# Attention by one neighbour and a quantised feed-forward on eight cores: the join in two halves, and five smaller moves in the queues

## The chip, the cores and the metric

One Trainium2 chip, eight cores. Each core computes 256 rows of the output (two tiles of 128 rows); two cores share one batch entry. The cores don't talk to each other. The metric is the device time in microseconds of the slowest core.

## The reference

```python
def reference(x, ctx, W0, a_self0, a_neigh0, b0, W1, a_self1, a_neigh1, b1, ffW1, ffW2):
    adj = layernorm(x)                                   # [4, 512, 512]
    def gat(h, adj, W, a_self, a_neigh, b):
        feat = einsum('nf,hfo->hno', h, W)
        e = (feat.a_self)[:, :, None] + (feat.a_neigh)[:, None, :]
        e = leaky_relu(e, 0.2) - 1e10 * (1 - adj)
        out = einsum('hnm,hmo->hno', softmax(e), feat) + b
        return elu(concat_heads(out))
    x = x + gat(gat(ctx, adj, W0, ..., b0), adj, W1, ..., b1)
    h = silu(bitlinear(layernorm(x), ffW1))              # 512 -> 2048
    return x + bitlinear(h, ffW2)                        # 2048 -> 512
def bitlinear(x, w):                                     # activations to 8 bits per row,
    return act_quant(x) @ weight_quant(w).T              # weights to -1, 0, 1 by mean |w|
```

The mask term is so large that the softmax puts all weight on the neighbour with the largest entry of its row of x. The kernel uses this ("one neighbour"), proves on the chip that it holds (the verdict), and has a general path that it branches to otherwise; that path does not run here.

## The kernel before, in words

Five engine programs, written out by hand, each a straight list of calls; semaphores join them. What sets the order on an engine is the order of the calls at the end of its program, and nothing else.

- **Transfers (sync_program, L560).** SP's queue issues everything but the bias of layer two, in this order: the four tiles of x (x_in 0 to 3), the packed context (packed_in), w0, the first two blocks of the feed-forward's W1 (ff_in[0][0] and [1]), the two halves of w1, then the other seven blocks of W1 (up to ff_in[0][8]) and nine of W2. No issue waits for work until the stores of the result: tile 0 whole, tile 1 in two halves (L579 to L584), all from SP.
- **Head.** VectorE finds the largest entry of each row of a tile (largest, L961), ScalarE makes the mask of all that is not it (mark_not_top, L829). TensorE transposes the masks of tiles 0 and 1 (turn_rows, L679), VectorE evicts them as the first hop (first_hop, L965). VectorE's order is largest 0, first_hop 0, largest 1, 2, 3, first_hop 1. TensorE then multiplies all four masks with the first hop in one accumulation of sixteen matmuls (join_hops, L685), which selects the neighbour of the neighbour. ScalarE and VectorE evict two blocks each (both_hops, L833 and L970).
- **Attention.** The selected context (select_ctx, L696; copy_yT, L871), layer one (gat_first, L703), its ELU (exp_first on ScalarE, L875; elu_first on VectorE, L981), layer two (bias_second, L709, a product with two rows that starts the accumulation, then gat_second, L713), its ELU (exp_second, L879; elu_second, L988), the sum with x (add_attention, L993), centring, and the rounding of x to 8 bits (centre, round_x, L997 to L1010). Tile 0 goes first; tile 1's part from add_attention on comes after the rounding of W1.
- **Weights.** Nine pieces of W1 are summed in magnitude as they land, ScalarE and VectorE sharing them (sum_pieces, L857 and L974, shares in SUMS, L502). TensorE adds the sums over the partitions (weight_total, L733), VectorE turns the total into a scale (weight_scale, L1012), and both round the pieces (round_pieces, L864; round_piece, L1026) and VectorE clips them (clip_block, L1029). W2 goes the same way later.
- **Hidden layer.** Four blocks of 512 columns for each tile (hidden, L747), silu over two blocks at a time with the per-row factor xdq of x (silus, L894). GpSimd makes that factor: x_rstd (L634), then x_dequant (L640). Before these GpSimd's list has row_distances (L590, for the verdict), which waits for the first rounding of x (L661).
- **h.** The largest value of h per row (hidden_max, scale_h, L1043 to L1052), rounding (round_h): tile 0 whole on GpSimd, tile 1's left half on GpSimd (L647) and right half on VectorE (L1054). TensorE transposes (turn_h, L760), ScalarE evicts (copy_hT, L902), TensorE projects with W2 (project, L769), VectorE writes the result (result, L1060).
- **Fills.** keep_clock (L674) issues matmuls on zeros into a bank that nobody reads, to keep TensorE at work. ScalarE's table of functions is switched once, from Exp to Silu, by warm(ACT.Silu) (L827, called at L935).

## Time and profile before

| | |
|---|---|
| median of 3 timed runs | 65.52 us (65.46 to 65.87) |
| the profiled execution's own time | 65.51 us |
| its span on the slowest core, core 0 | 63.6 us |
| spans of cores 1 to 7 | 62.1, 61.9, 63.3, 61.5, 63.2, 61.3, 63.2 us |
| busy on core 0 | TensorE 80%, VectorE 72%, ScalarE 67%, GpSimd 30% |
| moved on core 0 | 11.64 MB |

The span runs from the first to the last instruction; the time holds about 1.9 us more. A row of the timeline merges neighbouring instructions of one line: its first number is the start of the first, the second the time to the end of the last, xN their number; in brackets stands how long the engine was idle before it and what ended that. PE is TensorE, DVE VectorE, ACT ScalarE, POOL GpSimd, SPq and ACTq the queues in which transfers are issued. The granted clock is a share of TensorE's 2.4 GHz.

### The profile page before, as it was taken

What the parts mean: (1) busy time and instruction counts of PE and PEld (TensorE: products, weight loads), DVE (VectorE), ACT (ScalarE), POOL (GpSimd) and SP (SyncE); (2) the same over time, 40 slices, a digit from 0 to 9 for tenths busy, and PEclk for the clock granted to TensorE, in tenths of its full rate; (3) what the DMA queues carried; (4) which work ended last, traced back from release to release, by engine and by line L of the source; (5) the groups of instructions that cost most, each with busy time, mean ns of one, the idle gap of its engine ahead of it and who ended that gap; (6) DMA issues with size and microseconds to landing.
All of it is one profiled execution on the core that took longest, in us unless ns stands there. A gap on an engine that the chain in (4) does not pass through costs nothing.

```text
span 63.6 us, 814 instructions; the slowest of 8 cores (61.3 to 63.6 us)
## 1 busy us (share of the span) xinstructions
PE 50.6 (80%) x228; PEld 23.6 (37%) x228; DVE 45.6 (72%) x97; ACT 42.9 (67%) x75; POOL 18.9 (30%) x39
## 2 busy tenths in 40 slices
PE   0799679999799999965748876799999979999200
PEld 0234135765654234323222422344564714334000
DVE  3240870059789989993999999999797987993700
ACT  1731296067899799279999099976999999950000
POOL 4200033000130000288989800269048500600000
PEclk9999996579999999999999999999999999999975
DMA  0795989999999999999999820000000000000361
GB/s 0 185 254 124 309 303 355 304 355 332 304 360 317 331 342 344 355 309 345 340 332 359 314 76 0 0 0 0 0 0 0 0 0 10 0 0 0 108 213 34
DMA packets 4186, 11.64 MB, mean 183 GB/s; under 512 B 465, under 2 KB 721, under 8 KB 4178
## 3 DMA queue, kind: packets, MB, share of 16 engines
q1 hardware_dynamic: 4176, 11.55, 56.5%
q8 instruction: 3, 0.05, 0.3%
q14 instruction: 5, 0.04, 0.3%
q10 hardware_dynamic: 2, 0.00, 0.0%
HBM read 11.02 MB, written 0.52 MB: 181 GB/s over the span
## 4 chain that ended last, share of the span: by engine, by line
PE 38%; ACT 21%; POOL 14%; DVE 13%; issue 7%; DVEq 1%; ACTq 0%; POOLq 0%
PE bank_pair L677 7%; ACT w2q L861 7%; PE bank_pair L756 6%; PE bank L717 6%; PE bank_pair L691 5%; ACT hidden L899 5%; PE bank L778 4%; ACT hqT L905 3%; PE bank L700 3%; PE bank_pair L707 3%; POOL x_dequant L644 3%; ACT w2q L868 3%; POOL far L605 2%; DVE w2q L1023 2%; POOL x_rstd L638 2%
## 5 line engine op out<-in xcount | busy, mean ns | idle before, releaser
L978 DVE TENSOR_REDUCE w_sums<-ff_raw 128x1 f32<-128x1024 f32 (+1 forms) x9 | 9.6, 1090 | 0.0
L756 PE MATMUL bank_pair<-w1q,xqT 128*128 128x512 bf16 x32 | 7.6, 379 | 2.3 <-issue 1.7
L677 PE MATMUL bank_pair<-clock_fill 128*128 128x512 bf16 x22 | 7.6, 497 | 2.1 <-DVE clock_fill L1099 2.1
L677 PE MATMUL bank<-clock_fill 128*128 128x512 bf16 x34 | 8.5, 379 | 0.0
L778 PE MATMUL bank<-w2q,hqT 128*128 128x512 bf16 x32 | 7.8, 380 | 0.5 <-DVE w2q L1040 0.3
L717 PE MATMUL bank<-w,hT 128*128 128x512 f32 x16 | 7.4, 603 | 0.0
L899 ACT ACTIVATE hidden<-bank_pair,x_dequant 128x1024 f32<-128x1024 f32 x4 | 4.4, 1114 | 2.6 <-POOL x_dequant L644 2.0
L861 ACT ACTIVATE w2q<-ff_raw 128x1024 bf16<-128x1024 f32 (+1 forms) x6 | 5.9, 978 | 0.0
L756 PEld LDWEIGHTS bank_pair<-w1q,xqT 128*128 128x128 bf16 x32 | 2.8, 97 | 7.0 <-issue 3.1
L831 ACT ACTIVATE not_largest<-x_rows,top 128x512 f16<-128x512 f32 x4 | 2.7, 714 | 4.0 <-DVE top L963 4.0
L1045 DVE TENSOR_REDUCE h_block_max<-hidden 128x1 f32<-128x1024 f32 x4 | 4.9, 1213 | 0.4 <-ACT hidden L899 0.4
L778 PEld LDWEIGHTS bank<-w2q,hqT 128*128 128x128 bf16 x32 | 2.9, 97 | 5.1 <-DVE w2q L1040 2.1
L677 PEld LDWEIGHTS bank_pair<-clock_fill 128*128 128x128 bf16 x22 | 2.4, 124 | 5.7 <-issue 3.0
L650 POOL TENSOR_SCALAR h_rounded<-hidden,h_absmax 128x2048 f16<-128x2048 f32 (+1 forms) x2 | 3.7, 1826 | 2.9 <-DVE h_absmax L1052 2.9
L677 PEld LDWEIGHTS bank<-clock_fill 128*128 128x128 bf16 x34 | 3.2, 100 | 3.4 <-issue 0.6
L868 ACT ACTIVATE w2q<-ff_raw,w_scale 128x1024 int16<-128x1024 f32 x4 | 4.5, 1150 | 0.0
L717 PEld LDWEIGHTS bank<-w,hT 128*128 128x128 f32 x16 | 2.9, 189 | 4.0 <-issue 3.9
L868 ACT ACTIVATE w1q<-ff_raw,w_scale 128x1024 int16<-128x1024 f32 x4 | 4.3, 1132 | 0.0
L1040 DVE TENSOR_SCALAR w2q<-w2q 128x1024 bf16<-128x1024 int16 (+1 forms) x9 | 3.4, 396 | 0.8 <-ACT w2q L868 0.7
L905 ACT ACTIVATE hqT<-bank_pair 128x1024 bf16<-128x1024 f16 x4 | 4.0, 1014 | 0.0
L972 DVE TENSOR_SCALAR both_hops<-bank_pair 128x256 f32<-128x256 f32 x2 | 0.8, 420 | 4.3 <-PE bank_pair L691 4.3
L595 POOL TENSOR_SCALAR far<-top 128x1 f32<-128x1 f32 x4 | 1.1, 297 | 8.6 <-DVE x_rounded L1010 8.6
(107 smaller groups left out, 91.2 us busy)
## 6 DMA issues: line engine op xcount, KB each, us to landing
ff_raw<-in_ff SPq DMA_DIRECT2D x14, 512.0 KB, 15.7
x_rows<-in_x SPq DMA_DIRECT2D x4, 256.0 KB, 4.3
w<-in_w SPq DMA_DIRECT2D x2, 512.0 KB, 10.3
ff_raw<-in_ff SPq DMA_DIRECT2D x4, 256.0 KB, 16.0
ctx_b_a<-in_ctx SPq DMA_DIRECT2D x1, 266.0 KB, 6.2
w<-in_w SPq DMA_DIRECT2D x1, 256.0 KB, 6.8
out<-result SPq DMA_DIRECT2D x1, 256.0 KB, 2.7
out<-result SPq DMA_DIRECT2D x2, 128.0 KB, 2.7
```

The lines of the kernel that those rows point to most:

```text
L650: nc.gpsimd.tensor_scalar(h16[:, t, 0:width], hid[:, t, 0:width], ham[:, t, 2:3], ROUND16, ALU.mult, ALU.add).then_inc(hq, 1)
L677: nc.tensor.matmul(unused[:, 0:D], fill[:, 0:P], fill[:], start=True, stop=True)
L717: last = nc.tensor.matmul(ps_g[t][:], hT[:, c, t * P:(t + 1) * P], w1[:, c, :], start=False, stop=(c == KD - 1))
L756: last = nc.tensor.matmul(ps_1[f], xqT[:, t, kc, :], w1q[:, f, kc, :], start=(kc == 0), stop=(kc == KD - 1))
L778: last = nc.tensor.matmul(ps_out[t][:], hqT[:, t, kc, :], w2q[:, kc, :], start=(n == 0), stop=(kc == sum(PROJECT[-1]) - 1))
L861: nc.scalar.activation(halves(wq, i, first, count), halves(raw, i, first, count), ACT.Abs, accum_out=wsums[:, i, n:n + 1]).then_inc(summed ...
L868: nc.scalar.activation(piece(wint, i, j), piece(raw, i, j), ACT.Copy, scale=wscale[:, i:i + 1]).then_inc(rounded[i]["act"], 2)
L899: nc.scalar.activation(hid[:, t, first * D:(first + count) * D], pair[first // 2][:, at:at + count * D], ACT.Silu, scale=xdq[:, t:t + 1]). ...
L905: nc.scalar.activation(hqT[:, t, h:h + HK].rearrange("p c n -> p (c n)"), ps_h[t][:, h * P:(h + HK) * P], ACT.Copy, bias=-ROUND16).then_in ...
L978: nc.vector.tensor_reduce(wsums[:, i, n:n + 1], halves(raw, i, first, count), AX.X, ALU.add, apply_absolute_value=True).then_inc(summed[i] ...
L1040: nc.vector.tensor_scalar(halves(wq, 1, first, count), halves(wint, 1, first, count), -1.0, 1.0, ALU.max, ALU.min).then_inc(wq_done[1], 1)
L1045: link.add(nc.vector.tensor_reduce(hmx[:, t, n:n + 1], hid[:, t, first * D:(first + count) * D], AX.X, ALU.max, apply_absolute_value=True))
```

## The change

- **TensorE:** the join runs as tiles 0 and 1, then bias_second(0) and two fills, then tiles 2 and 3. The first fills are eight for nine; tile 1's mask is transposed straight behind tile 0's, ahead of three fills; the waits for x_in go. Ahead of weight_total(0) it waits for the seventh block of W1 (ff_in[0][6]) and runs four more fills.
- **VectorE:** largest 1 comes ahead of first_hop 0, first_hop 1 ahead of largest 2 and 3. sum_pieces(0, 3) moves behind round_x(0). It makes tile 0's factor (first_dequant) between the rounding of W1's pieces 3 and the first clip, and no longer rounds half of tile 1's h.
- **ScalarE:** the small squares, copy_yT and two squares of x change places; square_w1(1) comes behind exp_second(0); the table switch comes ahead of sum_pieces(0, 7), and copy_xT(0) behind it. The right half of tile 1's result is stored from ScalarE's queue.
- **GpSimd:** x_rstd(0) comes ahead of row_distances, which no longer waits for x's rounding; x_dequant makes tile 1's factor alone; round_h takes tile 1 whole.

```diff
--- before.py
+++ after.py
@@ -531,12 +531,12 @@
     top_done, not_top, turned, first_hop_set, hop_mm = (one(n) for n in (
         "top_done", "not_top", "turned", "first_hop", "hop_mm"))
     ct_act, ct_dve = one("ct_act"), one("ct_dve")
-    y_mm, yT_cp, h0_mm, e0, h0_done, g1_mm, e1, x2_done, xc_done, xsq_done, xstep, xdq_set = (one(n) for n in (
-        "y_mm", "yT_cp", "h0_mm", "e0", "h0_done", "g1_mm", "e1", "x2_done", "xc_done", "xsq_done", "xstep", "xdq_set"))
+    y_mm, yT_cp, h0_mm, e0, h0_done, g1_mm, e1, x2_done, xc_done, xsq_done, xstep, xrs_set, xdq_set = (one(n) for n in (
+        "y_mm", "yT_cp", "h0_mm", "e0", "h0_done", "g1_mm", "e1", "x2_done", "xc_done", "xsq_done", "xstep", "xrs_set", "xdq_set"))
     xq, xT, xqT_ready, hq = (one(n) for n in ("xq", "xT", "xqT", "hq"))
     h_dequantised = one("h_dequantised")
     f1, silu, hscale = each("f1_"), each("silu"), each("hscale")
-    hTt, hqT_ready, hq_right = one("hTt"), one("hqT"), one("hq_right")
+    hTt, hqT_ready = one("hTt"), one("hqT")
     f2, outr, stored = (each(n) for n in ("f2_", "outr", "stored"))
     sq_done, norm_sq, norm_row_set, v_in, v_mm, v_set, factors_set = (one(n) for n in (
         "sq_done", "norm_sq", "norm_row", "v_in", "v_mm", "v_set", "factors"))
@@ -578,10 +578,8 @@
             load(1, j)
         sp.wait_ge(outr[0], 1)
         sp.dma_start(out_v[:, 0, :], res[:, 0, :]).then_inc(stored[0], 16)
-        for n in range(2):
-            part = slice(n * D // 2, (n + 1) * D // 2)
-            sp.wait_ge(outr[1], n + 1)
-            sp.dma_start(out_v[:, 1, part], res[:, 1, part]).then_inc(stored[1], 16)
+        sp.wait_ge(outr[1], 1)
+        sp.dma_start(out_v[:, 1, 0:D // 2], res[:, 1, 0:D // 2]).then_inc(stored[1], 16)
         sp.wait_ge(verdict_ready, 1)
 
     def gpsimd_program(pool):
@@ -635,19 +633,18 @@
             s = slice(t, t + 1)
             pool.wait_ge(xsq_done, t + 1)
             link(nc.gpsimd.tensor_scalar(xve[:, s], xss[:, s], 1.0 / D, EPS * D * D, ALU.mult, ALU.add))
-            link(nc.gpsimd.tensor_tensor(xrs[:, s], xve[:, s], nhalf[:, 0:1], ALU.pow))
-
-        def x_dequant(t):
-            s = slice(t, t + 1)
-            pool.wait_ge(scaled[0], 1)
-            pool.wait_ge(xstep, t + 1)
-            nc.gpsimd.tensor_scalar(xdq[:, s], xan[:, s], xrs[:, s], wdeq[:, 0:1], ALU.mult,
+            nc.gpsimd.tensor_tensor(xrs[:, s], xve[:, s], nhalf[:, 0:1], ALU.pow).then_inc(xrs_set, 1)
+
+        def x_dequant():
+            pool.wait_ge(xrs_set, OT)
+            pool.wait_ge(xdq_set, 1)
+            pool.wait_ge(xstep, OT)
+            nc.gpsimd.tensor_scalar(xdq[:, 1:2], xan[:, 1:2], xrs[:, 1:2], wdeq[:, 0:1], ALU.mult,
                                     ALU.mult).then_inc(xdq_set, 1)
 
         def round_h(t):
             pool.wait_ge(hscale[t], 1)
-            width = FF // 2 if t else FF
-            nc.gpsimd.tensor_scalar(h16[:, t, 0:width], hid[:, t, 0:width], ham[:, t, 2:3], ROUND16,
+            nc.gpsimd.tensor_scalar(h16[:, t, :], hid[:, t, :], ham[:, t, 2:3], ROUND16,
                                     ALU.mult, ALU.add).then_inc(hq, 1)
 
         for i in (ident16, ident):
@@ -658,12 +655,10 @@
         link(nc.gpsimd.memset(phalf[:], 0.5))
         square_ctx()
         farthest_context()
-        pool.wait_ge(xq, 1)
+        x_rstd(0)
         row_distances()
-        x_rstd(0)
-        x_dequant(0)
         x_rstd(1)
-        x_dequant(1)
+        x_dequant()
         round_h(0)
         round_h(1)
         spread_factors()
@@ -682,8 +677,8 @@
                 last = nc.tensor.transpose(ps_s[t][:, c * P:(c + 1) * P], S[:, t, c * P:(c + 1) * P], ident16[:])
             last.then_inc(turned, 1)
 
-        def join_hops():
-            for r in range(RT):
+        def join_hops(rows):
+            for r in rows:
                 pe.wait_ge(not_top, r + 1)
                 if r == 0:
                     pe.wait_ge(first_hop_set, OT)
@@ -759,8 +754,6 @@
 
         def turn_h(t):
             pe.wait_ge(hq, t + 1)
-            if t:
-                pe.wait_ge(hq_right, 1)
             pe.wait_ge(silu[1], 2 * t + 2)
             for k in range(KF):
                 last = nc.tensor.transpose(ps_h[t][:, k * P:(k + 1) * P], h16[:, t, k * P:(k + 1) * P], ident16[:])
@@ -782,15 +775,14 @@
 
         pe.wait_ge(cols_set, 1)
         pe.wait_ge(ident_set, 1)
-        keep_clock(9, quarter[3])
+        keep_clock(8, quarter[3])
         turn_rows(0)
-        pe.wait_ge(x_in[1], 16)
+        turn_rows(1)
         keep_clock(3, quarter[3])
-        turn_rows(1)
+        join_hops(range(0, 2))
         bias_second(0)
-        pe.wait_ge(x_in[RT - 1], 16)
-        keep_clock(2, quarter[3])
-        join_hops()
+        keep_clock(2, single[0])
+        join_hops(range(2, RT))
         select_ctx()
         gat_first()
         keep_clock(2, single[0])
@@ -799,6 +791,8 @@
         gat_second(1, range(KD))
         keep_clock(4, single[0])
         turn_x(0)
+        pe.wait_ge(ff_in[0][6], 16)
+        keep_clock(4, single[1])
         weight_total(0)
         keep_clock(8, quarter[3])
         hidden(0, range(0, FC))
@@ -910,29 +904,29 @@
         warm(ACT.Exp)
         for t in range(RT):
             mark_not_top(t)
-        square_small(N_B0, 0, KD)
-        square_small(N_A, KD, 4 * D // P)
         squares(0)
         both_hops(0)
         both_hops(2)
+        square_small(N_B0, 0, KD)
+        square_small(N_A, KD, 4 * D // P)
         squares(1)
+        copy_yT()
         squares(2)
-        copy_yT()
-        squares(3)
         for c in range(KD):
             exp_first(c)
+        squares(3)
         square_w0()
         square_w1(0)
+        exp_second(0)
         square_w1(1)
-        exp_second(0)
         sum_pieces(0, 4)
         sum_pieces(0, 5)
         square_x2(0)
         exp_second(1)
-        copy_xT(0)
-        sum_pieces(0, 7)
         act.wait_ge(warmed, 1)
         warm(ACT.Silu)
+        sum_pieces(0, 7)
+        copy_xT(0)
         round_pieces(0, range(NP))
         silus(0, 0, 2)
         silus(0, 2, 2)
@@ -953,6 +947,8 @@
         copy_hT(1, range(1, 2))
         round_pieces(1, range(3, NP))
         act.wait_ge(warmed, 2)
+        act.wait_ge(outr[1], 2)
+        act.dma_start(out_v[:, 1, D // 2:], res[:, 1, D // 2:]).then_inc(stored[1], 16)
         act.wait_ge(verdict_ready, 1)
 
     def vector_program(dve):
@@ -1009,6 +1005,11 @@
             link(nc.vector.reciprocal(xA[:, s], xan[:, s]))
             nc.vector.tensor_scalar(q16[:, t, :], xc[:, t, :], xA[:, s], ROUND16, ALU.mult, ALU.add).then_inc(xq, 1)
 
+        def first_dequant():
+            dve.wait_ge(xrs_set, 1)
+            nc.vector.tensor_scalar(xdq[:, 0:1], xan[:, 0:1], xrs[:, 0:1], wdeq[:, 0:1], ALU.mult,
+                                    ALU.mult).then_inc(xdq_set, 1)
+
         def weight_scale(i):
             dve.wait_ge(wtotal[i], 1)
             link(nc.vector.tensor_reduce(wsum[:, i:i + 1], ps_total[:, V_TOTAL[i]:V_TOTAL[i] + len(SUMS[i])], AX.X,
@@ -1051,12 +1052,6 @@
             link(nc.vector.tensor_scalar(ham[:, t, 1:2], ham[:, t, 0:1], QMIN_SCALE, 1.0 / QMAX, ALU.max, ALU.mult))
             nc.vector.reciprocal(ham[:, t, 2:3], ham[:, t, 1:2]).then_inc(hscale[t], 1)
 
-        def round_h(t):
-
-            dve.wait_ge(hscale[t], 1)
-            nc.vector.tensor_scalar(h16[:, t, FF // 2:], hid[:, t, FF // 2:], ham[:, t, 2:3], ROUND16,
-                                    ALU.mult, ALU.add).then_inc(hq_right, 1)
-
         def result(t, left, right):
             dve.wait_ge(f2[t], 1)
             dve.wait_ge(h_dequantised, 1)
@@ -1098,11 +1093,11 @@
         nc.vector.memset(neg_one[:], -1.0)
         nc.vector.memset(fill[:], 0.0).then_inc(cols_set, 1)
         largest(0)
+        largest(1)
         first_hop(0)
-        largest(1)
+        first_hop(1)
         largest(2)
         largest(3)
-        first_hop(1)
         both_hops(1)
         both_hops(3)
         sum_pieces(0, 0)
@@ -1112,17 +1107,18 @@
         for c in range(KD):
             elu_first(c)
         sum_pieces(0, 2)
-        sum_pieces(0, 3)
         elu_second(0)
         add_attention(0)
         centre(0)
         round_x(0)
+        sum_pieces(0, 3)
         sum_pieces(0, 6)
         sum_pieces(0, 8)
         elu_second(1)
         weight_scale(0)
         round_piece(0, 1)
         round_piece(0, 3)
+        first_dequant()
         clip_block(0)
         round_piece(0, 4)
         clip_block(1)
@@ -1140,7 +1136,6 @@
         hidden_max(1, 0, 0, 2)
         hidden_max(1, 1, 2, 2)
         scale_h(1, 2)
-        round_h(1)
         sum_pieces(1, 8)
         closest()
         weight_scale(1)
@@ -1184,7 +1179,7 @@
 
             proved = nc.values_load(verdict[0:1, 0:1], min_val=0, max_val=1)
             nc.sync.wait_ge(stored[0], 16)
-            nc.sync.wait_ge(stored[1], 32)
+            nc.scalar.wait_ge(stored[1], 32)
         for engine in engines:
             engine.br_ne(proved, 0, on_true="attention_proved", on_false="attention_general").branch_hint(ahead[engine.engine])
         with nc.body("attention_general"):
```

## Rows read from the trace of the kernel before

**Rows 1.** The cores' spans and mean granted clock.

```profile
core 0: 63.6 us, clock 0.955
...
core 4: 61.5 us, clock 0.983
```

**Rows 2.** The page, part 2: granted TensorE clock in 40 slices, core 0.

```profile
PEclk9999996579999999999999999999999999999975
```

**Rows 3.** Timelines of core 0's engines, head: start us, us, engine, line, work, [idle before].

```profile
3.52 0.69 DVE L963 MAX8 top<-x_rows 128x8 f32<-128x512 f32 x1 [1.51 <-DMA x_rows<-in_x]
...
6.55 0.42 DVE L967 TENSOR_SCALAR first_hop<-bank 128x512 f16<-128x512 f16 x1 [2.33 <-PE bank L682]
...
6.89 1.87 DVE L963 MAX8 top<-x_rows 128x8 f32<-128x512 f32 x3
...
10.27 3.52 PE L691 MATMUL bank_pair<-first_hop,not_largest 128*128 128x256 f16 x16
...
22.30 0.69 ACT L881 ACTIVATE elu_exp_second<-bank,neg_one 128x512 f32<-128x512 f32 x1 [0.39 <-PE bank L717]
```

**Rows 4.** Timeline of core 2, the same columns.

```profile
8.68 0.69 DVE L963 MAX8 top<-x_rows 128x8 f32<-128x512 f32 x1 [0.36 <-DMA x_rows<-in_x]
...
10.21 1.91 PE L691 MATMUL bank_pair<-first_hop,not_largest 128*128 128x256 f16 x16
...
14.56 1.22 DVE L978 TENSOR_REDUCE w_sums<-ff_raw 128x1 f32<-128x1024 f32 x1 [0.52 <-DMA ff_raw<-in_ff]
...
20.95 0.69 ACT L881 ACTIVATE elu_exp_second<-bank,neg_one 128x512 f32<-128x512 f32 x1 [0.50 <-PE bank L717]
```

**Rows 5.** Timeline of core 4, the same columns.

```profile
13.53 1.22 DVE L978 TENSOR_REDUCE w_sums<-ff_raw 128x1 f32<-128x1024 f32 x1 [0.49 <-DMA ff_raw<-in_ff]
...
20.06 0.69 ACT L881 ACTIVATE elu_exp_second<-bank,neg_one 128x512 f32<-128x512 f32 x1 [0.39 <-PE bank L717]
...
24.79 0.67 ACT L881 ACTIVATE elu_exp_second<-bank,neg_one 128x512 f32<-128x512 f32 x1
...
27.34 0.36 PE L737 MATMUL bank<-w_sums,ones 128*128 128x9 f32 x2 [1.56 <-DVE w_sums L978]
```

**Rows 6.** Timelines of core 0's engines, around the total of W1.

```profile
28.56 0.62 ACT L861 ACTIVATE w1q<-ff_raw 128x512 bf16<-128x512 f32 x1
...
29.29 1.28 ACT L827 ACT_TABLE_LOAD   x1
...
29.32 0.39 PE L737 MATMUL bank<-w_sums,ones 128*128 128x9 f32 x2 [1.30 <-ACT w1q L861]
...
30.03 0.15 DVE L1016 TENSOR_SCALAR w_dequant<-w_sum 128x1 f32<-128x1 f32 x1
```

**Rows 7.** Timelines of core 0's engines, from the hidden layer to the second transpose.

```profile
35.24 1.89 PE L756 MATMUL bank_pair<-w1q,xqT 128*128 128x512 bf16 x8 [0.27 <-issue]
...
36.48 2.12 ACT L899 ACTIVATE hidden<-bank_pair,x_dequant 128x1024 f32<-128x1024 f32 x2 [1.53 <-POOL x_dequant L644]
...
34.65 1.74 POOL L644 TENSOR_SCALAR x_dequant<-x_step,x_rstd,w_dequant 128x1 f32<-128x1 f32 x1
...
41.75 0.34 POOL L644 TENSOR_SCALAR x_dequant<-x_step,x_rstd,w_dequant 128x1 f32<-128x1 f32 x1
...
42.56 1.98 POOL L650 TENSOR_SCALAR h_rounded<-hidden,h_absmax 128x2048 f16<-128x2048 f32 x1 [0.47 <-DVE h_absmax L1052]
...
46.97 1.68 POOL L650 TENSOR_SCALAR h_rounded<-hidden,h_absmax 128x1024 f16<-128x1024 f32 x1 [2.43 <-DVE h_absmax L1052]
...
51.52 1.02 ACT L905 ACTIVATE hqT<-bank_pair 128x1024 bf16<-128x1024 f16 x1
```

**Rows 8.** Timelines of core 0's engines and queues, stores, and ScalarE's one issue.

```profile
58.44 1.74 DVE L1063 SCALAR_TENSOR_TENSOR result<-bank,h_absmax,x_after_attention 128x512 f32<-128x512 f32 x3 [1.08 <-PE bank L778]
...
59.82 1.44 SPq L584 DMA_DIRECT2D out<-result  x2
...
0.81 0.53 ACTq L908 DMA_DIRECT2D ones_over_b<-in_b  x1
```

## Prediction

> **What bounds the kernel now.** I read the spans of the cores first, then the page's clock line, then the timelines of cores 0, 2 and 4, engine by engine. The spans fall into two groups: cores 0, 3, 5 and 7 take 63.2 to 63.6 us, the others 61.3 to 62.1 [rows 1]. The time is that of the slowest, 65.51 us for a span of 63.6, so 1.9 us lie around the span. The median of the timed runs is 65.52, the same, so sums made against the profile hold for it.
>
> What parts the groups is TensorE's clock in the join of the two hops. On core 0 the granted clock falls near 10.1 us to 0.5, the lower level (1.2 of 2.4 GHz), and comes back near 13.5 [rows 2]; before the fall TensorE had waited about 1.1 us for tile 1's mask and then run the bias product. The sixteen matmuls of the join take 3.52 us there [rows 3] and 1.91 on core 2, which kept the clock [rows 4]. Core 0 is late by this.
>
> The cores that kept it wait for something else. VectorE's queue holds the second sum of W1's magnitudes ahead of the first ELU, and on cores 2 and 4 this sum waits for its transfer, to 14.56 and 13.53 us [rows 4, 5]. Both groups then meet in one chain: the first Exp of layer two (20.95 and 20.06 on cores 2 and 4, 22.30 on core 0 [rows 3 to 5]), the second one 4.7 us after it, the last ScalarE sum, the product that totals W1 (T below; 29.32 on core 0, 27.34 on core 4 [rows 5, 6]), and from T all cores need the same: 63.6 - 29.3 = 34.3 and 61.5 - 27.3 = 34.2 us. So I work out where T comes to lie, and what changes behind it.
>
> **Part 1, the head (join in halves, tile 1's top and mask ahead, one fill less).** Before, VectorE looks for tile 1's top at 6.89, only behind the first hop of tile 0 at 6.55 [rows 3]. Now it can come straight behind tile 0's top, 3.52 + 0.69 = 4.2. When x's second tile lands no row tells; by 6.89 it had, without a wait. I take 4.5 (tiles are issued half a microsecond apart), so top and mask (0.69 and 0.72) are ready at 5.9. TensorE has turned both tiles by 6.4, the three fills run to 7.1, and VectorE's two evictions (0.42 each) end by 6.9. Half the join then takes 1.91 / 2 = 0.96 us at the full clock, to 8.1; the bias product 1.1 to 9.2 and two fills 0.45 to 9.65. Tile 3's mask needs its transfer (core 2: the top began at 8.68 [rows 4]), 0.69 and 0.72 us: at most 10.1. So the join ends between 10.6 and, where the clock rises late or a tile lands late, 11.5, instead of 13.8 on core 0 and 12.1 on core 2. The gap of 1.1 us that stood before the fall of the clock is gone, so I take the clock as kept; the bounds for the join are its two durations.
>
> On core 0, where TensorE's path decided, the first Exp of layer two (S) came 8.5 us behind the join's end (13.8 to 22.30 [rows 3]), so this path would now allow it at 19.1 to 20.0. **Here the gain is cut off.** No transfer is issued earlier: SP's queue waits for nothing that moves. The ELUs still stand behind VectorE's second sum, which can't start before its data is there (D, 13.5 to 14.6 us), and S follows D by 6.39 on core 2 and 6.53 on core 4 [rows 4, 5]. I take S = D + 6.5: 20.05 to 21.05, against 22.30 on core 0, and no earlier than before on cores 2 and 4.
>
> **Part 2, from S to T.** VectorE gets its third sum behind the rounding of x, so the second ELU need not wait for it; that saves 0.2 us on core 4, but on VectorE alone: its last sum ends by S + 7.2. ScalarE's order is what counts. One square of layer two's weights (1024 columns, like a sum, some 1.1 us) moves behind the first Exp, into the stretch where ScalarE waited for W1's blocks; its two sums and the square of x end near S + 4.8. So the second Exp stays at S + 4.7, to S + 4.8 (core 4: 20.06 to 24.79). But now the table load comes ahead of the last sum instead of behind it: Exp 0.68 (as the first, 0.69), load 1.28, its one-element activation some 0.1, and 0.76 from the last sum's start to the product (28.56 to 29.32 [rows 6]). T = S + 4.75 + 2.82 = S + 7.6 = D + 14.1. The four more fills of TensorE end at about S + 6.8 and are covered by this wait; without that cover each costs 0.22. For D = 13.55, T is 27.65: 1.7 earlier than core 0's, but 0.3 later than core 4's. For core 2 (D = 14.56) T is 28.6, against 29.3 on the slowest core of before. So the cores draw together, and the slowest is that with the latest landing.
>
> The Trainium skill, page "ScalarE: Activation LUTs", section "What ACT_TABLE_LOAD costs", puts a switch to another set at the load plus a drain of about 1.38 us, some 2.66 us in all. This trace shows the load at 29.29, right behind the sum before it, and before it no gap [rows 6], so the trace does not agree, and the sum above goes by the row; with the drain T would be 1.3 us later, as in rival 3.
>
> **Part 3, from T to the last silu.** VectorE paces this stretch without a pause. It now makes tile 0's factor: one more 128x1 operation of 0.15 us [rows 6], 0.17 with its gap; it waits for GpSimd's root, which is ready near S + 7 while the factor is wanted at T + 2.6, so no wait is added. GpSimd's row distances (six microseconds) now run behind the first root and end near T + 5, long before they are read. The first silu of tile 0 waited on GpSimd's factor to 36.48, T + 7.16 [rows 7]; now it can go as soon as two blocks are done, T + 5.9. But the second silu needs the last block: the products of the last eight matmuls ran 35.24 to 37.13 [rows 7], T + 7.8, plus 0.17 and the usual 0.1: T + 8.1 against T + 8.2. So of 1.3 us gained, 0.1 is passed on. ScalarE's weight rounding starts 0.3 earlier with the table out of the way; VectorE hides that.
>
> **Part 4, rounding of tile 1's h.** VectorE loses 0.76 us, but then only waits for W2's total, which ScalarE's sums set: nothing gained. GpSimd gets 2048 columns for 1024. Bounds: 1.98 us, tile 0's whole rounding, and twice the 1.68 of the half beside VectorE's own rounding, 3.4 [rows 7]. I take 2.0, since VectorE runs the same kind of sums beside it as beside tile 0's. It starts at 46.97 (old times) and ends at 49 to 50.4; the transposes take 1.06, and ScalarE copies them at 51.52: even the upper end is just covered. Beyond it each microsecond counts.
>
> **Part 5, the last store.** The result's last part was ready at 60.18 (58.44 + 1.74), but SP's two issues ran 59.82 to 61.26, one behind the other [rows 8]. From ScalarE's queue, which is idle, the second takes 0.53, the price of its only issue [rows 8]: to about 60.75, so 0.5 us are saved. The bounds are 0 (the two transfers hinder each other) and 0.64.
>
> **Sum.** T + 34.2 - 0.1 - 0.5 = T + 33.6. Core 2's landing gives 28.55 + 33.6 = 62.15, the others 61.2; with 1.9 around it 64.0 and 63.1. With one late core among eight I forecast **63.9 us**, 2.5% less; own range 63.2 to 64.6.
>
> **Rivals.**
> 1. The clock falls anyway, within the second half of the join or the product behind it. For: between the halves stands the same bias product, and only two fills. Against: the fills and eight matmuls now lie where the 1.1 us gap was. A half-clock stretch of 3.4 us costs at most 1.7 of matmul time; TensorE's path is 1.0 or more ahead of the sums', so 0.4 to 0.7 are left: 64.4.
> 2. A later block of W1: D differs by 1.0 us between three cores of one execution. If the slowest core's is another 0.9 later, everything is: 64.9. Against: such a core would already have shown a span near 62.8.
> 3. The table switch costs more where it now stands, directly behind an Exp: up to a second 1.28, T = D + 15.4, 65.1 us. Against: the load row of before. The drain that the Trainium skill names in "ScalarE: Activation LUTs" would be such a cost.
> 4. **Slower:** GpSimd's whole-tile rounding of tile 1 becomes the bound. It decides from 3.4 us on. GpSimd stretches when VectorE rounds beside it: its 128x1 factor took 1.74 us at 34.65 and 0.34 at 41.75 [rows 7]. If the rounding is late enough to meet VectorE's rounding of W2 and takes three times 1.98, 5.9, the second half of the projection moves by 2.5: 66.4 us. Against: VectorE rounds W2 only once W2's total is there, which is after GpSimd's 49. The Trainium skill speaks for it: "SBUF — State Buffer", section "SBUF: two separate sides", says that VectorE and GpSimd share one port pair under an exclusive lock, the loser waiting for the whole instruction. The two factor rows agree with that, but it wants VectorE in such an operation, and until that total it has sums and operations on single rows.
>
> **How the numbers follow.** Forecast 0.66, rival 1 0.14, rival 2 0.09, rival 3 0.06, rival 4 0.05. About 1% (0.65 us) is what a measurement of this kernel can tell from no change, so faster means below 64.86 and slower above 66.2. The forecast and rival 1 lie below 64.86 but for 0.03, half of rival 2 does and a third of rival 3: 0.84. Above 66.2 lies rival 4 but for 0.01: 0.04. The rest, 0.12, is within 1%. Below 63.0 even the cores with the earliest landing would have to gain more than their sum gives; the range ends at 65.1, where rival 3 lies: 63.0 to 65.1.
>
> **What would show it.** Right: a clock of 1.0 on all cores from 8 to 15 us; the join in two groups of eight, 0.9 to 1.0 us each; the second sum of VectorE waiting for its transfer on every core and the first Exp of layer two 6.5 later; the total 7.5 to 7.7 behind the first Exp of layer two; core spans within about 1 us, 61 to 62; VectorE as releaser of the first silu, TensorE of the second; GpSimd's second rounding near 2.0 us; the last issue on ScalarE's queue. Wrong: a core that falls to 0.5 and is slowest; ELUs that wait for ScalarE, with no wait of the sums ahead of them (then the head's gain is not cut off and the time is nearer 63); a load that takes over 1.5 us; TensorE's second turning of h released by GpSimd later than 50.

## The result, and the profile after

The changed kernel takes 64.59 us (median of 4 runs, 64.51 to 68.39), the kernel before beside it on the same chip 65.69 (65.46 to 65.99). The ratio is 0.986, with an interval of 0.983 to 0.989: 1.4% faster, where 2.5% were forecast (63.9 us). The time lies in the range; one term of the sum fell the other way. Some executions of every kernel come out slow, by a die at a lower granted clock or by single cores that are held up: medians and ranges hold them too, ratios leave them out, and where too few others remain there is no ratio. The profiled execution took 64.64 us for a span of 62.73, so 1.9 us lie around the span as before.

The cores' spans, the answer to [rows 1]:

```profile
core 0: 62.3 us, clock 1.000
...
core 2: 62.1 us, clock 0.988
...
core 4: 61.9 us, clock 0.993
core 5: 62.7 us, clock 0.988
...
core 7: 62.7 us, clock 0.977
```

The page's clock line and its share of transfers, of core 7 (62.68 us, core 5 took 62.73); the first answers to [rows 2]:

```profile
PEclk9999999999999999999999999999999999999955
DMA  0594999999999999999999960000000000000540
```

The two groups of cores are gone: 61.9 to 62.7 us instead of 61.3 to 63.6. The 0.5 in the middle of the head is gone as well, on all eight cores; a 0.5 shows only behind the last matmul.

The timeline of core 5, head (columns as in [rows 3]):

```profile
4.34 0.69 DVE L959 MAX8 top<-x_rows 128x8 f32<-128x512 f32 x1 [2.33 <-DMA x_rows<-in_x]
...
5.77 0.69 DVE L959 MAX8 top<-x_rows 128x8 f32<-128x512 f32 x1 [0.73 <-DMA x_rows<-in_x]
...
8.28 1.03 PE L686 MATMUL bank_pair<-first_hop,not_largest 128*128 128x256 f16 x8
9.24 1.12 PE L706 MATMUL bank<-ones_over_b,ones 2*128 2x512 f32 x2
...
10.74 1.04 PE L686 MATMUL bank_pair<-first_hop,not_largest 128*128 128x256 f16 x8
```

The join is two groups of eight at 1.03 and 1.04 us, the price of the higher level of the clock: [rows 4] had 1.91 for sixteen. Before, on core 0, it was 3.52 [rows 3].

Core 2, VectorE's second sum of W1 and a later ScalarE sum, and core 4, the second sum and the first Exp of layer two; they answer to [rows 4] and [rows 5]:

```profile
13.18 1.22 DVE L974 TENSOR_REDUCE w_sums<-ff_raw 128x1 f32<-128x1024 f32 x1 [0.28 <-DMA ff_raw<-in_ff]
...
23.23 1.06 ACT L855 ACTIVATE w1q<-ff_raw 128x1024 bf16<-128x1024 f32 x1 [0.45 <-DMA ff_raw<-in_ff]
```

```profile
13.87 1.22 DVE L974 TENSOR_REDUCE w_sums<-ff_raw 128x1 f32<-128x1024 f32 x1 [0.48 <-DMA ff_raw<-in_ff]
...
20.41 0.69 ACT L875 ACTIVATE elu_exp_second<-bank,neg_one 128x512 f32<-128x512 f32 x1 [0.81 <-PE bank L712]
```

The sum waits for its transfer on both. On core 2 a ScalarE sum waits for its own block as well, later on: this is new, and it makes the total on this core late (S at 19.57, T at 27.75, 8.18 apart).

Core 0, from the second Exp of layer two to tile 0's second silu, the answer to [rows 6] and [rows 7]:

```profile
24.95 0.69 ACT L875 ACTIVATE elu_exp_second<-bank,neg_one 128x512 f32<-128x512 f32 x1 [0.27 <-PE bank L712]
25.66 1.28 ACT L821 ACT_TABLE_LOAD   x1
26.95 0.20 ACT L821 ACTIVATE table_input<-table_input 1x1 f32<-1x1 f32 x1
27.06 0.61 ACT L855 ACTIVATE w1q<-ff_raw 128x512 bf16<-128x512 f32 x1
...
27.82 0.39 PE L732 MATMUL bank<-w_sums,ones 128*128 128x9 f32 x2 [0.96 <-ACT w1q L855]
...
33.68 1.12 ACT L893 ACTIVATE hidden<-bank_pair,x_dequant 128x1024 f32<-128x1024 f32 x1 [0.45 <-PE bank_pair L751]
...
35.81 1.11 ACT L893 ACTIVATE hidden<-bank_pair,x_dequant 128x1024 f32<-128x1024 f32 x1 [1.01 <-PE bank_pair L751]
```

Each line begins where the one before ends, up to the product L732: Exp, load, one element, last sum. Both silus of tile 0 are released by TensorE; before, the first one waited for GpSimd's factor [rows 7].

Core 5, GpSimd's two roundings of h and the end, the answer to [rows 7] and [rows 8]:

```profile
41.71 1.97 POOL L647 TENSOR_SCALAR h_rounded<-hidden,h_absmax 128x2048 f16<-128x2048 f32 x1 [0.69 <-DVE h_absmax L1053]
...
45.87 1.97 POOL L647 TENSOR_SCALAR h_rounded<-hidden,h_absmax 128x2048 f16<-128x2048 f32 x1 [2.19 <-DVE h_absmax L1053]
...
57.35 1.74 DVE L1058 SCALAR_TENSOR_TENSOR result<-bank,h_absmax,x_after_attention 128x512 f32<-128x512 f32 x3 [1.08 <-PE bank L771]
58.13 0.35 SPq L580 DMA_DIRECT2D out<-result  x1
58.73 0.57 SPq L582 DMA_DIRECT2D out<-result  x1
59.18 0.39 ACTq L951 DMA_DIRECT2D out<-result  x1
```

The last issue ends at 59.57, 0.48 behind the result's last write (59.09); before it was 1.08 behind. The forecast of the issue held. But the span goes on to 62.73. The view of the transfers shows why; its last column is the time from issue to landing:

```profile
q14 instruction: 4, 0.03, 0.3%
...
out<-result SPq DMA_DIRECT2D x1, 128.0 KB, 2.0
out<-result ACTq DMA_DIRECT2D x1, 128.0 KB, 3.5
```

Before, both halves took 2.7 us in the median. I call the time from the result's last write to the end of the span the **tail**. Over the eight cores it was 3.03 to 3.46 before, mean 3.26; it is 3.26 to 4.21 now, mean 3.70.

The slowest core in three pieces (T is the start of the product that totals W1):

```
                     T       T to last write    tail    span
before, core 0      29.32        30.86          3.46    63.64
forecast            28.55        T to end 33.6          62.15
after, core 5       28.40        30.69          3.64    62.73
```

The first two pieces came as forecast, the first of them by two misses that cancel (part 2 below). The tail was to be 0.5 shorter and is 0.2 longer on the slowest core, 0.44 on the mean.

**Theory A.** Two words on what the trace holds there. The stores of tile 1 count on one semaphore; each half adds 16, one from each transfer engine. Thirty of the 32 had come 2.0 to 2.6 us behind the result's last write on most cores in both kernels; the last one came at 2.9 to 3.3 before and at 3.2 to 4.1 after. And VectorE has nothing left behind the result but its branch, so it branches at once, 0.18 us ahead of the last write's end, and 1.0 to 1.6 us behind this end an instruction fetch of 8,192 bytes runs, a single packet. It took 0.31 to 0.94 us before and 0.60 to 1.73 after. So the fetch would stand ahead of one transfer engine's share of both stores; on which engine a packet ran these traces don't show. The Trainium skill, page "DMA: Bandwidth & Descriptors", section "Why a DMA increments its semaphore by 16 and not by 1", says that the engines finish independently and that only the full 16 means that all has landed; the landings here agree, 30 against 32. **Rival:** ScalarE's queue is itself slower to land.

### The profile page after: what moved, and what is told of

It reads as the page before. It is cut to its first block, busy times and chain, and to the rows that moved or that the text cites. A ratio compares the mean times of both kernels' runs of the same rounds, so it can differ in the third digit from the quotient of the medians.

```text
span 62.7 us, 816 instructions; the slowest of 8 cores (61.9 to 62.7 us)
## 1 busy us (share of the span) xinstructions
PE 49.2 (79%) x231; PEld 22.5 (36%) x231; DVE 45.3 (72%) x97; ACT 42.9 (69%) x75; POOL 20.6 (33%) x38
## 4 chain that ended last, share of the span: by engine, by line
PE 33%; ACT 22%; DMA 16%; issue 8%; DVE 8%; SPq 5%; DVEq 1%; ACTq 0%
DMA ff_raw<-in_ff 16%; PE bank_pair L751 12%; PE bank L712 12%; ACT w2q L855 7%; PE bank L771 4%; ACT hidden L893 4%; ACT hqT L899 3%; PE bank_pair L672 3%; SPq L567 3%; ACT w2q L862 3%; DVE w2q L1024 2%; ACT L821 2%; PE bank L706 2%; DVE w_sums L974 1%; ACT elu_exp_second L875 1%
## 5 line engine op out<-in xcount | busy, mean ns | idle before, releaser
L672 PE MATMUL bank<-clock_fill 128*128 128x512 bf16 x40 | 10.1, 379 | 0.0
L672 PE MATMUL bank_pair<-clock_fill 128*128 128x512 bf16 x19 | 6.1, 475 | 2.1 <-DVE clock_fill L1094 2.1
L672 PEld LDWEIGHTS bank<-clock_fill 128*128 128x128 bf16 x40 | 3.7, 100 | 4.3 <-issue 1.3
L647 POOL TENSOR_SCALAR h_rounded<-hidden,h_absmax 128x2048 f16<-128x2048 f32 x2 | 3.9, 1970 | 2.9 <-DVE h_absmax L1053 2.9
L959 DVE MAX8 top<-x_rows 128x8 f32<-128x512 f32 x4 | 2.8, 692 | 2.8 <-DMA x_rows<-in_x 2.8
L603 POOL TENSOR_SCALAR far<-far 128x1 f32<-128x1 f32 x1 | 4.4, 4431 | 0.1
L635 POOL TENSOR_SCALAR x_var_eps<-x_centred_sumsq 128x1 f32<-128x1 f32 x2 | 0.4, 190 | 11.8 <-ACT squares L881 11.8
```

The costliest lines, as they stand in the source:

```text
L603: link(nc.gpsimd.tensor_scalar(far[:, 0, 0:1], far[:, 1, 0:1], far[:, 1, 1:2], far[:, 1, 2:3], ALU.min, ALU.min))
L647: nc.gpsimd.tensor_scalar(h16[:, t, :], hid[:, t, :], ham[:, t, 2:3], ROUND16, ALU.mult, ALU.add).then_inc(hq, 1)
L672: nc.tensor.matmul(unused[:, 0:D], fill[:, 0:P], fill[:], start=True, stop=True)
```

## The experiments

Each was timed beside the kernel before; its median there was 65.98 us for experiments 1 to 4, 65.98 for 5 to 8 and 65.39 for 9 to 12, the last four on another chip than the others. Diffs are against the changed kernel, where not said otherwise.

**1. VectorE waits for the stores.**

```diff
             nc.scalar.wait_ge(stored[1], 32)
+            nc.vector.wait_ge(stored[1], 32)
```

> The changed kernel, with one wait more: VectorE waits for tile 1's stores to have landed before it branches. Theory A (the tail is long because the fetch of instructions that follows VectorE's early branch sits on one of the 16 transfer engines while the stores want it): the last landing follows the result's last write by 2.5 to 2.8 us on every core instead of 3.3 to 4.2, the fetch row of queue 14 in that stretch is gone, and the time falls by 0.8 to 1.2 us against the changed kernel, to 63.3 to 63.8 (3% under the kernel before). Rival B (it is the second queue itself that is slow): the distance stays at 3.3 to 4.2 and the time near 64.6.

Measured: 63.77 us, ratio 0.967 (0.959 to 0.975), below the changed kernel by 1.3% in the medians and by 1.9% in the ratios. The tail is 2.20 to 2.58 on all cores, mean 2.41, even shorter than expected. From the view of its transfers (core 0, where the changed kernel had 3.6 for ScalarE's half):

```profile
q14 instruction: 3, 0.02, 0.1%
...
out<-result SPq DMA_DIRECT2D x1, 128.0 KB, 2.4
out<-result ACTq DMA_DIRECT2D x1, 128.0 KB, 2.2
```

One packet less on the instruction queue, and ScalarE's half lands 2.2 us behind its issue. The fetch now begins 3.3 us or more behind the last write, when all has landed. VectorE's early branch, with its fetch, is the cause of the long tail, and the rival falls: the queue is the same here. That the fetch stands in the way on one transfer engine is how I read it; no run shows the engine.

**2. The right half stored by SP again.**

```diff
-        sp.wait_ge(outr[1], 1)
-        sp.dma_start(out_v[:, 1, 0:D // 2], res[:, 1, 0:D // 2]).then_inc(stored[1], 16)
+        for n in range(2):
+            part = slice(n * D // 2, (n + 1) * D // 2)
+            sp.wait_ge(outr[1], n + 1)
+            sp.dma_start(out_v[:, 1, part], res[:, 1, part]).then_inc(stored[1], 16)
...
-        act.wait_ge(outr[1], 2)
-        act.dma_start(out_v[:, 1, D // 2:], res[:, 1, D // 2:]).then_inc(stored[1], 16)
```

> The changed kernel with tile 1's right half stored from SP's queue again, as before. Theory A, with ScalarE's queue making it worse: result's last write to the end of the span 3.0 to 3.5 us again, as in the kernel before, and 0.2 to 0.6 us faster than the changed kernel: 64.1 to 64.4. Rival (my forecast: ScalarE's queue saves 0.5): 0.5 us slower than the changed kernel, 65.1.

Measured: 65.23 us (64.07 to 66.54), no ratio. In the profiled execution three cores had late W1 blocks (T at 29.1 to 29.5 on cores 0 to 2, 27.2 to 27.6 on the others), so the time says nothing. Its tails do: 3.27 to 4.67, where 3.0 to 3.5 were expected. A long tail needs no store on ScalarE's queue, and nothing here says that this queue makes it worse.

**3. The table load behind the sum.**

```diff
-        act.wait_ge(warmed, 1)
-        warm(ACT.Silu)
-        sum_pieces(0, 7)
         copy_xT(0)
+        sum_pieces(0, 7)
+        act.wait_ge(warmed, 1)
+        warm(ACT.Silu)
```

> The changed kernel with the table switch behind the last sum again, and the copy of x ahead of that sum. If the load ahead of the sum costs its 1.4 us on the path to W1's total, the total comes at the first Exp of layer two + 6.8 to 7.2, then set by VectorE's last sum or the copy, instead of + 7.6: 0.4 to 0.7 earlier on every core, and the time 0.2 to 0.6 below the changed kernel. Rival (VectorE's last sum sets the total anyway): no difference, and 0.3 us lost on ScalarE's first rounding, hidden by VectorE.

Measured: 64.01 us, ratio 0.972 (0.964 to 0.979). T comes 7.29 behind the first Exp of layer two (S) on five cores, instead of 7.55 at best, and from T to the last write it takes 30.68 as before the edit. So the load's place ahead of the sum costs 0.26 us, less than the 0.4 to 0.7 expected. The median is 0.58 below the changed kernel's; what the other 0.3 is stays open. On ScalarE alone it is 0.53: from the second Exp to the last sum 2.11 us (core 0 above), and 1.58 in the order of before; half of that is hidden, as VectorE's own last sum now ends late (the row in experiment 9).

**4. The head as before.**

```diff
-        keep_clock(8, quarter[3])
+        keep_clock(9, quarter[3])
         turn_rows(0)
+        pe.wait_ge(x_in[1], 16)
+        keep_clock(3, quarter[3])
         turn_rows(1)
-        keep_clock(3, quarter[3])
-        join_hops(range(0, 2))
         bias_second(0)
-        keep_clock(2, single[0])
-        join_hops(range(2, RT))
+        pe.wait_ge(x_in[RT - 1], 16)
+        keep_clock(2, quarter[3])
+        join_hops(range(RT))
```

(and VectorE's order of tops and hops.)

> The changed kernel with the head as before: join in one piece, tile 1's top behind tile 0's first hop, nine fills. If the head gives all of the gain through the clock, about half of the cores fall to 0.5 in the join, their first Exp of layer two comes near 22.2 and the total at 22.2 + 7.6 = 29.8: time 66.0 to 66.6, 0.5 to 1 us above the kernel before. Rival (the other parts give something by themselves): between 65.0 and 65.7.

Measured: 66.43 us (65.60 to 66.75). The clock falls in the join on cores 2, 3, 5 and 7, S is at 22.2 to 22.5 there and T at 29.7 to 30.0, S + 7.55. The time alone settles little (65.60 to 66.75 us, beside a median of 65.98), the trace does: without the head the rest of the change gains nothing. From S to T it takes 0.52 us more than before (7.55 for 7.03), and behind T 0.16 less.

**5. The head alone,** put into the kernel before.

> The kernel before with the head alone (tops, masks, join in halves, one fill less); the rest as before. Theory A (the head gives more than the whole gain, the rest takes some back): the clock is kept on all cores, the first Exp of layer two starts at 19.6 to 20.5 as in the changed kernel, the W1 total (T) comes 7.03 behind it as before (26.7 to 27.6), the result's last write 30.85 behind T, the tail from there to the end of the span 3.0 to 3.5: the median lies at 63.2 to 64.2, up to 0.8 below the changed kernel. Rival B (the other edits carry part of the gain): 64.6 or more.

Measured: 64.95 us, ratio 0.984 (0.977 to 0.990), the same gain as the whole change. Theory A held for T: 26.74 to 27.48 on seven cores (the eighth had a late block and a fall of its clock at 18.8). It missed in the tail, 3.67 to 4.16 on cores 2 to 7 for 3.0 to 3.5, with both stores on SP's queue and no other edit of the change. And it missed in the time, by 0.75 above its upper end. The tail is a part of that: with it the slowest of the seven comes to 62.3 + 1.9 = 64.2, and with a tail of 3.5 it would be 0.6 less. The 0.75 from there to the median stay open. So the lengthening of the tail came with the head, which touches nothing there.

**6. ScalarE's store alone,** put into the kernel before.

> The kernel before with one edit: the right half of tile 1's result is stored from ScalarE's queue, which also takes the last wait. Theory A (the step of the forecast that failed is the tail: the transfer engine that fetches VectorE's instructions behind its branch also has a share of the stores, and the second queue does not get around it): the tail stays at 3.0 to 3.5 or grows to 4.2, the median is 0 to 0.5 above the kernel before. Rival B (the prediction's Part 5): the tail shrinks by 0.5, the median too. The clock's fall on some cores is as before.

Measured: 66.39 us, ratio 1.006 (1.000 to 1.013): no gain. Tails 3.24 or less on six cores, but 4.00 and 3.53 on cores 4 and 5. Those two had fallen behind together: their last writes are at 60.39 and 60.26, while in the other three pairs one core is 1.4 to 2.1 us later than the other.

This and experiment 5 gave **a sharper theory:** the fetch is long when the neighbour's end falls on the same moment. Each core's times count from its own first instruction; that the two cores of a pair start together is assumed, no trace shows it. I sorted the 64 cores of the eight kernels without VectorE's wait that stand above and in experiment 8 (before and after among them) by the distance of the last writes within the pairs 0 and 1, 2 and 3, 4 and 5, 6 and 7:

```
distance in the pair   cores   mean tail (from, to)    mean fetch (from, to)
0.8 us or less          44     3.81 (3.05 to 4.67)     1.19 (0.35 to 1.99)
over 1.2 us             20     3.18 (2.88 to 3.46)     0.62 (0.31 to 0.94)
```

Of the 20 cores far apart none is over 3.46, and four kernels (experiments 2, 4, 5 and 6) have cores in both rows. Without experiments 2, 4 and 5, whose profiled executions were the least even, the means are 3.74 (26 cores) and 3.19 (14). On all 64 the span ends 1.09 to 1.87 us behind the end of the fetch, 1.44 on the mean, so a long fetch goes with a long tail core by core. Before, all four pairs were 1.2 to 2.0 us apart, since the clock fell on one core of each; after, all are within 0.44. The Trainium skill says in "HBM Reference", section "Specifications (TRN2)", that the two cores of a pair share one memory domain's bandwidth. The sorting agrees with such a pair, but no run here shows which part they meet in.

**7. VectorE's wait in the kernel before.**

> The kernel before with one wait more: VectorE waits for tile 1's stores ahead of its branch. Theory A (the instruction fetch behind VectorE's branch holds the last landings in the kernel before too): the tail falls from a mean of 3.26 us to some 2.5, the median by 0.6 to 0.8. Rival B (the fetch matters only beside a store from ScalarE's queue): no change, within 0.2.

Measured: 65.90 us, ratio 0.992 (0.982 to 1.003): the 0.6 to 0.8 us less that were expected don't show in the time, which is inconclusive, since the number of cores whose clock falls varies. The tail fell from 3.26 to 2.59 on the mean, as theory A said.

**8. VectorE's second sum behind the first ELUs.**

```diff
-        sum_pieces(0, 1)
         ctx_norms()
...
             elu_first(c)
+        sum_pieces(0, 1)
         sum_pieces(0, 2)
```

> The changed kernel with VectorE's second sum of W1 (and the context's norms) behind the first ELUs instead of ahead of them for the sum. Theory A (the join's end and the sum's transfer bind within 0.4 us of each other): the first Exp of layer two comes 8.99 behind the last matmul of the join's start on every core, 0 to 0.4 earlier than now on cores 1, 2, 3, 6 and 7 and not on 0, 4, 5; the median is within 0.3 of the changed kernel. Rival B (the prediction's Part 1: the transfer alone holds the ELUs, and TensorE's path would allow 1 us more): the first Exp is earlier by 0.5 to 1.0 on all cores, and so is the median. Rival C: the sum moved behind makes the last sum late and the total 0.3 to 0.5 later.

Measured: 65.37 us, ratio 0.988 (0.979 to 0.996), no better than the changed kernel (its median is 0.78 above, where at most 0.3 was expected). S comes 8.99 behind the join's last matmul on seven cores: TensorE's path decides, at 19.3 to 20.4 there. But T follows S by 7.55 to 8.31, and lies at 27.2 to 28.0, 0.2 earlier than now on the mean. What a core wins at S it waits for again at ScalarE's sums, core 5:

```profile
22.09 1.06 ACT L855 ACTIVATE w1q<-ff_raw 128x1024 bf16<-128x1024 f32 x1 [0.71 <-DMA ff_raw<-in_ff]
```

**9. Both gains together:** VectorE's wait, and the table load behind the sum.

> The changed kernel with two edits: VectorE waits for tile 1's stores ahead of its branch, and the Silu table load stands behind the last ScalarE sum again. Theory A (the two gains are separate: the tail 2.2 to 2.6 us instead of 3.70 on average, T 7.29 instead of 7.55 behind the first Exp of layer two): core spans 60.2 to 61.5, a median of 63.0 to 63.6, faster than before, than the changed kernel and than either edit alone. Rival B (the table's place only changes which sum is late, as on the cores where VectorE's last sum waits): 63.7 or more, no better than the wait alone.

Measured: 63.19 us (62.95 to 63.36), ratio 0.966 (0.961 to 0.971): faster than both kernels. Over experiment 1 alone (0.967) the ratio shows no gain; that the table's place adds to it is read from T. Its slowest core against the others:

```profile
core 0: 60.3 us, clock 1.000
core 1: 60.9 us, clock 1.000
...
core 5: 60.1 us, clock 1.000
core 6: 60.9 us, clock 0.994
```

T is S + 7.29 on all eight, the tail 2.13 to 2.85. From core 1, around the total:

```profile
26.74 0.62 ACT L855 ACTIVATE w1q<-ff_raw 128x512 bf16<-128x512 f32 x1
27.26 0.19 ACT L855 ACTIVATION_READ_ACCUMULATOR w1q<-ff_raw 128x1 f32 x1
27.47 1.28 ACT L821 ACT_TABLE_LOAD   x1
...
27.77 0.36 PE L732 MATMUL bank<-w_sums,ones 128*128 128x9 f32 x2 [0.70 <-DVE w_sums L974]
```

The load is beside the product again, and the product now waits for VectorE's last sum.

**10. VectorE's wait, and both stores on SP's queue.**

> The changed kernel with VectorE's wait for the stores ahead of its branch, and both halves of tile 1's result stored by SP as before. With the fetch out of the way this measures the second queue by itself, against the same kernel with ScalarE's store (tail 2.20 to 2.58, mean 2.41). Theory A (the second issue costs little, since the landing and not the issue is the long part): tail 2.4 to 2.7, 0 to 0.3 longer. Rival B (the prediction's Part 5 was right but for the fetch): tail 2.8 to 3.0, 0.5 longer. The median follows: 63.8 to 64.1 or 64.3.

Measured: 63.63 us, ratio 0.972 (0.964 to 0.980). Tail 2.34 to 2.96, mean 2.61, against 2.39 on the mean of the 24 cores that have the wait and ScalarE's store (experiments 1, 9, 12). The second queue is worth 0.2 us, not 0.5.

**11. The kernel before without its first nine fills.**

> The kernel before without its first nine clock fills, so that TensorE has not run before tile 0's transposes and its clock rises late on every core; the edits of the change are all absent. It is meant to bring the cores of each pair (0 and 1, 2 and 3, 4 and 5, 6 and 7) together without the head of the change. Theory A (the two cores of a pair hold up each other's instruction fetch when their results end within 0.7 us; over 1.2 us apart they don't): pairs within 0.7 have a mean tail of 3.6 to 4.0 and a fetch of 0.8 us or more, pairs over 1.2 apart 3.0 to 3.4. Rival B (the long tail belongs to the head or to ScalarE's store): 3.0 to 3.5 on all cores. The first Exp of layer two comes 8.99 behind the last matmul of the join's start or later, at 22 to 23.5; the median is 66.0 to 67.5.

Measured: 67.90 us, ratio 1.035 (1.028 to 1.042). All cores run the join, or most of it, at the lower level (2.8 to 3.2 us from the first matmul's start to the last one's). The tail is 3.86 to 4.44, mean 4.06, the longest of all, with the old head and SP's stores: rival B falls. Time and tails lie above what theory A expected too (66.0 to 67.5 us, 3.6 to 4.0). For the pairs it is no clean test: no pair came over 1.2 us apart, and here a second instruction fetch, 16,384 bytes and 0.90 to 1.88 us, begins 0.9 to 1.9 us behind the last write too (in the other kernels it begins ahead of it). It is one more case of fetches in this place, not of a neighbour: the one of 8,192 bytes took only 0.73 us on the mean.

**12. Half of tile 1's rounding back on VectorE,** on top of experiment 9.

```diff
+            width = FF // 2 if t else FF
+            nc.gpsimd.tensor_scalar(h16[:, t, 0:width], hid[:, t, 0:width], ham[:, t, 2:3], ROUND16,
...
         scale_h(1, 2)
+        round_h(1)
```

> The kernel with the two edits (VectorE's wait, the table load behind the sum) and the right half of tile 1's h rounded by VectorE again. Theory A (the prediction's Part 4: this rounding is hidden on either engine): from the W1 total to the result's last write 30.6 to 30.8 as without the edit, the median within 0.2 of the kernel with the two edits alone. Rival B (GpSimd's 1.97 us for the whole tile holds up TensorE's second turning of h): this distance is shorter by 0.3 or more. Rival C (VectorE's 0.76 us are wanted for the sums of W2): longer by 0.3 or more.

Measured: 64.69 us over five executions (62.42 to 67.59), no ratio, because single cores were held up by 2 to 5 us in three of them; the time can't tell the 0.2 us that were asked for. The profiled one is undisturbed and shows what was asked: from T to the last write 30.67 to 30.68 on all cores, as in experiment 9. The two lines of core 0:

```profile
44.18 0.75 DVE L1060 TENSOR_SCALAR h_rounded<-hidden,h_absmax 128x1024 f16<-128x1024 f32 x1
44.24 1.68 POOL L648 TENSOR_SCALAR h_rounded<-hidden,h_absmax 128x1024 f16<-128x1024 f32 x1 [2.19 <-DVE h_absmax L1056]
```

The half takes GpSimd 1.68 us beside VectorE, the whole 1.97 beside VectorE's sums: giving VectorE its half saves 0.3 us, in a place that is covered.

## Why the forecast came so, point by point

**What bounds the kernel: right for the cores that lose the clock** (for the others see part 1). Two groups of cores, parted by the clock in the join. Experiments 4 and 5 show that the head carries all of the gain; no experiment takes its edits apart.

**Part 1: right in size, half right in its reason.** The clock was kept on all eight cores, the join ends at 10.3 to 11.8 (forecast 10.6 to 11.5). S came at 19.57 to 20.49 (forecast 20.05 to 21.05, since the slowest landing was 13.87 and not 14.56), and S - D is 6.39 where D binds (forecast 6.5). But D, the start of VectorE's second sum, binds on five cores only. On 0, 4 and 5 TensorE's path decides, S 8.99 behind the join's last matmul's start, and it isn't 1 us ahead of the sums but level with them. "Here the gain is cut off" was right for a further reason: experiment 8 frees S from D, and the time doesn't fall, because the later W1 blocks hold ScalarE.

Two readings of the trace before were wrong here. TensorE's path was not 1 us ahead before either: S is 8.99 behind the last matmul's start on cores 1, 4 and 6 as well, so of the four cores that kept the clock only core 2 (9.10) waited for the sum. And "the gap of 1.1 us is gone, so I take the clock as kept" named no cause. Core 4 kept the clock in both kernels, with such a gap in both; the transposes of tile 1's mask, first before, then after:

```profile
7.61 0.40 PE L682 MATMUL bank<-ident,not_largest 128*128 128x128 f16 x4 [1.23 <-ACT not_largest L831]
```

```profile
7.19 0.40 PE L677 MATMUL bank<-ident,not_largest 128*128 128x128 f16 x4 [1.10 <-ACT not_largest L825]
```

Core 5 lost the clock before with a gap of 0.91. That the new head keeps it is shown on all cores; which part of the head does, the runs leave open.

**Part 2: right where the blocks are in time.** T - S is 7.55 on cores 0, 4 and 7 (forecast 7.6), 7.73 to 8.18 on the five others, where a sum waits for a block: that price was missing. T on the slowest core was 28.40 for 28.55, and that it came so near is luck: S was 20.49 for 21.0, as no core's sum was as late as the 14.56 I had counted with, and T - S was 7.91 for 7.6. The load took 1.28 us directly behind the Exp, with no gap ahead of it; of the drain of 1.38 us that the Trainium skill states in "ScalarE: Activation LUTs", section "What ACT_TABLE_LOAD costs", neither place of the load shows anything, so rival 3 is refuted. Experiment 3 gives the move's price, 0.26 us.

**Part 3: right but for one releaser.** First silu T + 5.86 (5.9), second T + 7.99 (8.1), and 30.69 to the last write for 30.85: 0.16 passed on, for 0.1. What releases the first silu is TensorE, and not VectorE as I had said.

**Part 4: right.** 1.97 us for the whole tile, for 2.0; nothing gained or lost, as experiment 12 shows. Rival 4 did not come: the rounding never met an operation of VectorE that stretched it.

**Part 5: wrong, and it is the miss.** The term is the 0.5 us taken off for the last store. I had read [rows 8] as the end of the kernel: the issue ends 0.5 us earlier, so all does. The issue did; the end of the span hangs on the last of 32 landings, and that hangs on an instruction fetch. By the second queue 0.2 us are won (experiment 10; 0.14 without the wait, from 3.24 to 3.10 for cores far apart in their pairs), within my bounds of 0 to 0.64. Against it stands what no rival of mine had: the head draws the two cores of each pair together, and the tail of a core is then 0.63 us longer (3.81 for 3.18). The two together, +0.43 on the mean, agree with what was measured (+0.44); as both kernels are among those sorted, this is no test of its own. That the landing waits for VectorE's early fetch is shown by experiments 1 and 7; that the neighbour lengthens the fetch rests on the sorting of 64 cores and was set by no experiment of its own.

Rivals 1 and 2 did not come: no core's clock fell in the join, and the latest second sum began at 13.87 (in experiment 1 one core had 14.81, and was the slowest by 0.75).

## What to carry to other kernels

Read the end of a span by its landings, not by its issues: thirty of the last 32 increments can be in 1.8 us ahead of the last one (core 7 after the change), and an engine that branches early sets off an instruction fetch while the stores run. One wait ahead of the branch was worth 1.3% here (64.59 to 63.77, 1.9% by the ratios), about as much as the whole change. And when a change takes away a spread between cores, look for what the spread had kept apart: the 1.8 us that the head alone won at T (29.32 to 27.48 on the slowest undisturbed core) were real, and part of them went back at the end. A forecast of a time can hold because two of its steps miss in opposite directions, so each step wants its own reading.

## What the hardware showed that I had not expected

- An instruction fetch of 8,192 bytes took 0.31 to 1.99 us beside stores, and with it out of the way the span ended 0.7 to 1.3 us earlier (tail 3.26 to 2.59 in the kernel before, 3.70 to 2.41 in the changed one).
- Two cores of a pair that end within 0.8 us of each other have tails of 3.81 us on the mean, those over 1.2 us apart 3.18. With VectorE's wait all tails are 2.03 to 3.01 on 40 cores; none of these pairs was over 1.15 us apart, so whether the distance still counts there is open.
- GpSimd's last step of the row distances, one column wide, took 4.43 us beside VectorE's roundings of W1 on six cores of the changed kernel and 1.3 on the other two (core 2; spans on GpSimd are rough in these profiles):

```profile
30.43 0.68 DVE L1034 TENSOR_SCALAR w1q<-w1q 128x2048 bf16<-128x2048 int16 x1
30.50 4.43 POOL L603 TENSOR_SCALAR far<-far 128x1 f32<-128x1 f32 x1
```

Four such columns (L593) took 1.10 us together a little earlier. That is the behaviour that rival 4 feared, in a place where nobody waits; "SBUF — State Buffer", section "SBUF: two separate sides", of the Trainium skill states an exclusive lock between the two engines. This row agrees in part: GpSimd was held up, but for longer than any one of VectorE's instructions beside it (0.75 us at most).
